# The first expert layer's tail is computed inside the linear-attention block, among its first chunk's projections

### What is the reference?

```python
x = x + diff_attention(layernorm(x))
x = x + ffn(layernorm(x))                 # "m1": 8 experts, 2 per token
x = x + decay_attention(layernorm(x))     # the block that the change fills
x = x + ffn(layernorm(x))                 # "m2": the same experts again

# decay_attention: b=2, n=1024, D=128, H=16 heads of 64
q, k, v = elu(x@Wq)+1, elu(x@Wk)+1, x@Wv
a = sigmoid(x@Wa + ba + 2)                # one decay per token and head
S = a*S + k v^T ; z = a*z + k             # over the sequence
out = (q.S) / (q.z + 1e-6) ; return out @ Wo

# ffn: scores = softmax(x@router_w.T), best 2, weights normalised
out = sum_e w_e * (silu(x@wg_e) * (x@wu_e)) @ wd_e
```

### What was edited?

Where the tail is computed.

- The sums, moments, normalised rows, transposes and decay logits leave the expert block; the decay block now begins with them. TensorE does the first chunk's keys, values and queries between the quarters.
- GpSimd adds the second expert's rows of quarters 1 to 3 and normalises the last quarter; VectorE makes the first chunk's minima and value copies, which ScalarE made.
- Eight instead of four heads of chunk 0 take their decay rows from PSUM. `ln(ez + 1)` is one instruction with a bias.
- `GB` and the normalised rows lie over the gate and up weights in `W3`. These weights, 4 MB, are read again from DRAM in four parts, ahead of the loads of decay rows for chunks 10 to 13.
- The weights of the decay block are loaded from slot `SLOTS - 12` on instead of after the results.
- Far fewer `unread_products` stand between the quarters.

```diff
@@ moe, sync @@
-                    sp.wait_ge(xt_done, SLOTS)
+                    sp.wait_ge(xt_done, SLOTS - 12)
                     follow["load_first"](sp)
                 results_in(sp, 0)
-                sp.wait_ge(gathered[NQ - 1][0], 16)
-                prefetch(sp)
@@ moe, tensor @@
                 if follow is not None:
                     output_weights()
                     unread_products(26)
-                    for t in range(NT):
-                        pe.wait_ge(weighted, t + 1)
-                        unread_products(2)
-                    for q in range(NQ):
-                        rows_turn(q)
-                        if q:
-                            decay_logits(q - 1)
-                        if q < NQ - 1:
-                            unread_products(4)
-                    decay_logits(NQ - 1)
-                    unread_products(8)
@@ decay_attention, sync @@
+                    if t in (10, 11, 12, 13):
+                        front["load_again"](sp, t - 10)
@@ decay_attention, tensor @@
+                unread_products(12)
+                pe.wait_ge(weighted, TQ)
+                unread_products(18)
+                rows_turn(0)
+                unread_products(4)
                 pe.wait_ge(w_loaded, 16 * 3)
                 keys(0, 0)
...
                 first_values_of(0)
...
+                rows_turn(1)
+                decay_logits(0)
+                decay_logits(1)
+                unread_products(4)
+                rows_turn(2)
+                decay_logits(2)
+                unread_products(6)
+                first_keys_turn(0)
+                first_queries(0)
+                first_keys_turn(1)
+                rows_turn(3)
+                pe.wait_ge(elu_done, 2)
+                first_queries(1)
+                decay_logits(3)
                 pe.wait_ge(kt_copied, 2)
                 first_values_of(1)
+                unread_products(6)
+                pe.wait_ge(const_d, 5)
+                pe.wait_ge(lab_ready, 1)
+                pe.wait_ge(last_turned_copied, 1)
+                rows_of_first(0)
+                pe.wait_ge(v_done, 1)
+                decays_summed()
+                pe.wait_ge(lab_ready, 2)
+                rows_of_first(1)
+                rows_of_decays()
                 pe.wait_ge(lt_copied, 1)
                 pe.wait_ge(expd_done, 1)
                 scores(0, 0, 0)
@@ decay_attention, scalar @@
+                weigh_results(0)
+                weigh_results(1)
+                weigh_results(2)
+                deviations(0, quarter(0), 1)
+                weigh_results(3)
+                rows(0)
+                turned_copy(0)
+                deviations(1, quarter(1), 2)
+                rows(1)
+                deviations(2, quarter(2), 3)
+                turned_copy(1)
+                rows(2)
+                turned_copy(2)
+                deviations(3, quarter(3), 4)
+                nc.scalar.activation(gone[:], ident[:, 0:1], ACT.Exp)
+                first_exp(0)
+                first_exp(1)
+                first_kt_copy(0)
+                first_kt_copy(1)
+                first_exp(2)
+                first_exp(3)
+                decays()
+                first_exp_decay(0)
+                factors()
+                first_exp_decay(1)
                 step(0, 0)
@@ decay_attention, gpsimd @@
                 constants()
+                for q in range(1, NQ):
+                    add_second(q)
+                x_copy(0, 0)
+                x_copy(1, 1)
+                last_quarter()
                 mask(0, 0)
```

More of the change, by code:

```diff
@@ L1389, in weigh @@
                                              scale=wts[:, 1, TQ * q + t:TQ * q + t + 1]).then_inc(weighted, 1)
[L1391 to L1405, removed]
                 if follow is None:
@@ L1540, in _ @@
                 y_copy(SLOTS - 1)
[L1542 to L1559, removed]
+                for q in range(NQ if follow is None else 0):
                     dve.wait_ge(gathered[q][0], 16)
@@ L1569, in _, with decay_attention @@
                       .then_inc(summed, 1)
[L1570 to L1585, removed]
-                    nc.vector.scalar_tensor_tensor(out=mz[:], in0=zz[:], scalar=-1.0, in1=zz[:], op0=ALU.mult, op1=ALU.min)
-                    nc.vector.tensor_tensor(route["LX"][:], zr[:, :, 16:], sd[:].unsqueeze(2).to_broadcast([P, NT, E]), ALU.mult)
-def decay_attention(nc, X, ident, weights, LR, norm, route, XNT, zz, mz):
+def decay_attention(nc, X, ident, weights, LR, norm, route, front):
+    NQ, TQ = 4, 4
+    XNT, GB, gathered, wts, WAX, ba, XN = (front[k] for k in ("XNT", "GB", "gathered", "wts", "WAX", "ba", "XN"))
     NT, CPS, D, H, DH = 16, 8, 128, 16, 64
-    HP, HG = H // 2, 4
+    HP, HG = H // 2, 8
     VW = DH + 1
@@ L1632, in decay_attention, with quarter @@
         O = sb("O", [P, 2, H, VW])
-        ez, lz, rem = (O[:].rearrange("p b h v -> p (b h v)")[:, m * NT * H:(m + 1) * NT * H]
-                               .rearrange("p (t h) -> p t h", h=H) for m in range(3))
+        zz, mz, ez, lz, rem = (sb(n, [P, NT, H]) for n in ("zz", "mz", "ez", "lz", "rem"))
+        rstd, shift, gone = sb("rstd", [P, NT]), sb("shift", [P, NT]), sb("gone", [P, 1])
+        sd, mv, stats = norm["sd"], norm["mv"], norm["stats"]
+        HE = H + E
+        def quarter(q):
+            return slice(TQ * q, TQ * q + TQ)
         rd = sb("rd", [P, H])
@@ L1735, in keys_turn, with rows_turn, decay_logits, rows_of_first @@
                     last.then_inc(kt_done, 1)
+                def rows_turn(q):
+                    if q >= 2:
+                        pe.wait_ge(turned_copied, q - 1)
+                    for j in range(TQ):
+                        if q < NQ - 1:
+                            pe.wait_ge(rows_ready, TQ * q + j + 1)
+                        else:
+                            pe.wait_ge(last_rows, j + 1)
+                        last = nc.tensor.transpose(ROWS_TURNED[q][:, j * P:(j + 1) * P], XN[:, TQ * q + j, :], ident[:])
+                    last.then_inc(rows_turned, 1)
+                def decay_logits(q):
+                    if q < NQ - 1:
+                        pe.wait_ge(turned_copied, q + 1)
+                    else:
+                        pe.wait_ge(last_turned_copied, 1)
+                    for t in range(TQ * q, TQ * q + TQ):
+                        last = nc.tensor.matmul(ZP[:, t * HE:(t + 1) * HE], XNT[:, t * P:(t + 1) * P], WAX[:],
+                                                start=True, stop=True)
+                    if q == NQ - 1:
+                        last.then_inc(z_done, 1)
+                def rows_of_first(g):
+                    for h in range(4):
+                        last = nc.tensor.matmul(LR0[g][:, h * P:(h + 1) * P], laB[:, 4 * g + h], triu[:], start=True, stop=True)
+                    last.then_inc(rows_done, 1)
+                def decays_summed():
+                    laf = la[:].rearrange("p t h -> p (t h)")
+                    nc.tensor.matmul(LP, triu[:], laf, start=True, stop=True)
+                    nc.tensor.matmul(LTOT, ones[:], laf, start=True, stop=True).then_inc(l_done, 1)
+                def rows_of_decays():
+                    pe.wait_ge(l_ready, 1)
+                    for g in range(2):
+                        last = nc.tensor.transpose(LTP[:, g * P:(g + 1) * P],
+                                                   L[:, CPS * g:CPS * g + CPS].rearrange("p t h -> p (t h)"), ident[:])
+                    last.then_inc(lt_done, 1)
                 def outputs_turn(t, c):
@@ L1799, in within_chunk @@
                 def within_chunk(t, b, i):
+                    if t == 0 and i == 0:
+                        pe.wait_ge(expd_done, 2)
                     pe.wait_ge(w_done, t * 4 + (i + 1))
@@ L1873, in first_queries, with unread_products, first_keys_turn @@
                     last.then_inc(proj_done, 1)
+                def unread_products(count):
+                    for _ in range(count):
+                        nc.tensor.transpose(OI[:, 0:P], ident[:], ident[:])
+                def first_keys_turn(c):
+                    pe.wait_ge(elu_done, c + 1)
+                    if c:
+                        pe.wait_ge(kt_copied, 1)
+                    for j in range(4):
+                        hp = 4 * c + j
+                        last = nc.tensor.transpose(TR[:, j], Kn[:, 0, hp * P:(hp + 1) * P], ident[:])
+                    last.then_inc(kt_done, 1)
@@ L1881, in _ @@
-                pe.wait_ge(lab_ready, 1)
-                for h in range(HG):
-                    last = nc.tensor.matmul(LR0[:, h * P:(h + 1) * P], laB[:, h], triu[:], start=True, stop=True)
-                last.then_inc(rows_done, 1)
-                pe.wait_ge(l_ready, 1)
-                for g in range(2):
-                    last = nc.tensor.transpose(LTP[:, g * P:(g + 1) * P],
-                                               L[:, 8 * g:8 * g + 8].rearrange("p t h -> p (t h)"), ident[:])
```

(143 more changed lines are left out.)

209 lines of the change are left out of this document (104 added, 105 removed).

### Where does the old version spend its time?

The page is one execution under the profiler, slowest core; times in us unless marked ns, Lnnn a source line. Parts: engine busy times, 40 slices in busy tenths (PEclk is TensorE's granted clock), DMA queues, the critical chain, the costliest instruction groups (busy, mean ns, idle before and its releaser), DMA issues. The chain is left out here.

```text
span 1097.4 us, 27259 instructions
## 1 busy us (share of the span) xinstructions
PE 989.4 (90%) x10416; PEld 673.7 (61%) x10416; DVE 750.2 (68%) x1515; ACT 747.7 (68%) x1513; POOL 430.8 (39%) x573
## 2 busy tenths in 40 slices
PE   5989999999999999964999988999999999589993
PEld 3333333333333333553999975787878878579993
DVE  6789999999999998885333354667666676733333
ACT  4647888888888887634666557776777768456663
POOL 3652221222211122223667403555555553267751
PEclk9878999999999999995999978999999999889997
DMA  2234211111111110061111232221212211111114
GB/s 73 75 91 125 61 31 31 32 45 46 31 31 31 31 32 2 32 201 53 50 47 49 53 134 73 78 75 44 78 41 78 75 43 41 39 42 48 50 42 127
DMA packets 40038, 64.73 MB, mean 59 GB/s; under 512 B 10024, under 2 KB 21032, under 8 KB 37992
## 3 DMA queue, kind: packets, MB, share of 16 engines
q1 hardware_dynamic: 31736, 50.14, 14.3%
q0 software_dynamic: 4992, 10.23, 3.5%
q10 hardware_dynamic: 3184, 2.63, 0.7%
HBM read 47.86 MB, written 14.68 MB: 57 GB/s over the span
## 5 line engine op out<-in xcount | busy, mean ns | idle before, releaser
L803 ACT ACTIVATE PB<-S 128x512 f32<-128x512 f32 x576 | 307.9, 597 | 72.3 <-PE S L609 67.5
L915 DVE TENSOR_REDUCE mx<-S 128x2 f32<-128x1024 f32 (+1 forms) x192 | 207.5, 1127 | 8.6 <-PE S L595 8.6
L871 POOL TENSOR_SCALAR_AFFINE_SELECT PB<-PB 128x512 f32<-128x512 f32 x128 | 79.0, 635 | 307.9 <-ACT PB L803 307.8
L644 PE MATMUL PV<-PB,VP 128*32 128x256 f32 (+2 forms) x2432 | 178.2, 380 | 0.0
L1527 DVE TENSOR_TENSOR m_hs<-m_gs,m_UP 128x512 f32<-128x512 f32 x78 | 53.6, 688 | 158.6 <-ACT m_gs L1363 156.4
L609 PE MATMUL S<-W 50*128 50x512 bf16 (+3 forms) x768 | 124.2, 329 | 4.9 <-ACT PB L803 4.2
L595 PE MATMUL S<-W 48*128 48x512 bf16 (+3 forms) x640 | 94.9, 327 | 13.1 <-DVE mx L911 4.9
L1204 POOL DMA_INDIRECT yd_rows<-m_ys,m_target x78 | 76.6, 982 | 59.1 <-DVE m_ys L1534 59.1
L644 PEld LDWEIGHTS PV<-PB,VP 128*32 128x32 f32 x2432 | 51.7, 108 | 69.3 <-issue 59.3
L1198 POOL DMA_INDIRECT m_xs<-xn_rows,m_source x78 | 75.8, 971 | 45.9 <-issue 23.2
L595 PEld LDWEIGHTS S<-W 48*128 48x128 bf16 x640 | 26.9, 94 | 108.8 <-issue 42.7
(11 more groups left out here) (328 smaller groups left out, 1915.7 us busy)
## 6 DMA issues: line engine op xcount, KB each, us to landing
d_LQ<-l_rows SPq DMA_DIRECT2D x15, 1024.0 KB, 4.9
W<-qk_parts SPq DMA_DIRECT2D x210, 32.0 KB
qk_parts<-OT SPq DMA_DIRECT2D x24, 256.0 KB, 3.0
W<-qk_parts SPq DMA_DIRECT2D x30, 96.0 KB
W<-in_L_ffn_w_gate SPq DMA_DIRECT2D x1, 2048.0 KB, 9.4
W<-in_L_ffn_w_up SPq DMA_DIRECT2D x1, 2048.0 KB, 14.4
xn_rows<-m_XN SPq DMA_DIRECT2D x8, 256.0 KB, 2.3
m_GB<-yd_rows SPq DMA_DIRECT2D x8, 256.0 KB, 5.7
```

What stands on the lines that cost most here:

```text
L644: ins = nc.tensor.matmul(PV[32 * u:32 * u + 32, shift + col:shift + end], VP[:, g, kb, u // 2, :], PB[:, slot, col:end], start=(kb == 0 an ...
L803: nc.scalar.activation(PB[:, j % NPB, :], S2[:, j % 3, :], ACT.Exp, scale=SC).then_inc(exp_done, 1)
L871: nc.gpsimd.affine_select(out=tri, in_=tri, compare_op=ALU.is_ge, fill=0.0, base=0, pattern=[[0, U], [1, P]], channel_multiplier=-1).then_ ...
L915: nc.vector.reduce_max(mx[:, g % 2, c, :, heads[0], qb], S1[:, b, :, 0:w], AX.X)\
```

### How fast was the old version?

| | |
|---|---|
| time, median of 3 | 1089.85 us (1088.95 to 1095.23) |
| profiled execution | 1099.23 us, span 1097.4 us |
| mean granted TensorE clock | 0.949 |
| TensorE matmul busy | 989.4 us (90%) |
| VectorE busy | 750.2 us (68%) |
| ScalarE busy | 747.7 us (68%) |
| GpSimd busy | 430.8 us (39%) |

### Faster or slower?

Change in run time: +0.41%.

| | before | after |
|---|---|---|
| time, median | 1090.48 us (1088.4 to 1095.4, 42 runs) | 1095.68 us (1092.16 to 1099.52, 42 runs) |
| ratio, 95% interval | | 1.0041 (1.0031 to 1.005) |
| span of the profiled execution | 1097.4 us | 1095.8 us |

The change costs 5.2 us. The two profiled executions do not show it in their spans: the expert layer's first scatter starts at 524.59 us in the one of before and at 517.71 us here, 6.9 us apart ahead of the tail, and the same start varies from 517.35 to 524.41 us among the nine traces of the changed kernel and its relatives. From the first to the last scatter it is 104.3 us in every trace.

The account below looks back on a forecast made before the run. One dependent chain of 40.3 us, from expert results to chunk 0's first masked product, was taken as the bound; gains of 6.5 us at high clock and 0 to 1 at low mixed to 3.5: 1086.3 us, range 1081 to 1091.5.

Parts of the forecast that it names:

- The engines' meeting falls under the wait for the results: Expert block's end between logits and logarithms: its meeting of engines, about 1.5 us, would be hidden by the result wait.
- The projections in TensorE's queue: Between the quarters: ScalarE waits behind them for turned quarters; logits at about 658 at high clock, about 664 at low.
- 7.5 to 8 us behind the logarithms: From logarithms to chunk 0's first masked product: sums, rows, two groups of exponentials and factors remain, 4.5 us less.
- The way to the other side: Clock falls earlier, at the first quarter; projections double, chunk 0 begins at the low clock: 3 us slower, 1093 us.
- The reload of 4 MB: Outside the dependent chain, in a stretch where transfers have slack: the only new work there, given no cost.

### Why was the prediction wrong?

The prediction was 1086.3 us, 3.5 us faster; the kernel became 5.2 us slower, 1095.68 us.

**The main cause.** In the tail of the first expert layer the change adds more to the dependent chain than it takes away. From the issue of the result loads to chunk 0's first masked product (TensorE's product of values and masked scores, with which the chunk steps begin) it was 44.6 and 43.1 us in two executions before, and 49.3 and 48.0 us in two after. By means of the two: the first use of the results is 2.1 us later, the first quarter's normalisation 1.8 us longer, the logits another 4.7 us later; the end of the expert block behind the logits is saved for 1.8 us, and chunk 0's work behind the logarithms for 2.0 us. That is 4.8 us in all, of which 1.0 us comes back between chunk 0's first and second group of masked products; 1.4 us of the measured 5.2 are not accounted for. With GpSimd's additions and last quarter back on VectorE, more idle-time products (transposes that feed nothing) on TensorE, and the exponential table loaded early (and the square-root table too, which alone did nothing), the time was 1090.85 us, ratio 0.9992 (0.9974 to 1.001): the loss is gone. So the loss sat in what these parts touch, the clock among it. The shares of the parts are read from single traces; the timed runs of the parts alone, ratios 1.0025 to 1.0042, don't separate them, and no run took back the later first use.

**"The engines' meeting falls under the wait for the results": the step that failed first.** The meeting behind the logits did go, and from logits to logarithms it is 3.2 us instead of 5.0. But the new block begins 6.0 us after the issue of the result loads, and VectorE had used them after 4.0 to 4.3 us. The sum priced the meeting at 1.5 us and saw it hidden; here it is not, and it costs 2.1 us. Moving ScalarE's last table load forward, and TensorE's last 26 idle-time products out of the block, left the first use at 6.24 us. The start followed GpSimd's last scatter by 7.38 us and the issue of the result loads by 5.98 us in each trace; which of the two holds it is open. Before the change the tail itself stood in this time.

**The work moved to GpSimd: left out of the sum.** The prediction gave neither the additions nor the last quarter a cost, and no reason for it. VectorE waited for GpSimd's first addition (1.04 and 0.37 us), and then its four products took 3.19 and 3.15 us beside the next two additions instead of 1.11. With this work back on VectorE they took 1.11 us, and from first use to first shift (the last small step ahead of the normalised rows) it was 5.2 us instead of 7.6 and 6.9. The Trainium skill, "SBUF — State Buffer", section "SBUF: two separate sides", says that VectorE and GpSimd share a pair of ports under an exclusive lock, and that VectorE's instructions with two inputs in SBUF need it against a GpSimd instruction that reads SBUF; both kinds meet here. By that rule, the trace agrees: 1.11 us alone, 3.19 us together. The last quarter's rows took 3.14 us on GpSimd instead of 1.11, but they were ready at 654.5 us and their turns began at 657.2, so they held nothing. How much of the first quarter's 1.8 us reaches the logits no pair of runs at like clock shows.

**The projections in TensorE's queue: right mechanism, right about the clock's part, wrong odds.** The forecast had the logits about 26.7 us after the issue of the loads at a high clock and 32.7 us at a low one. Measured: 30.6 us where more idle-time products kept the clock at 1.00, and 35.3 and 34.9 us after the change, where the keys took 3.75 us. Of the 3.9 us that are missing at the high clock, 2.0 are the later first use and 1.5 the longer way from there to the first shift; 0.4 us lie behind it. At the low clock the logits were another 2.4 us later than forecast. The forecast mixed high and low about evenly; in both traces of the change the clock was 0.50 at the key projections, after stretches with few products: TensorE was busy 1.16 and 1.77 of 5 us. The clock did not fall sooner after the issue of the loads than before the change (15.6 and 15.5 us, against 15.3 and 16.2); the work was later, so that the keys met it.

**"7.5 to 8 us behind the logarithms": mis-sized.** It took 10.8 and 9.8 us, against 12.6 and 12.0 before, so 2.0 us were saved and not 4.5. Two terms were missing. The sums came at the low clock (4.7 and 4.5 us from logarithms to negated sums; 3.0 us at 1.00). And the count has no load of the exponential table: before the change it ran while the sums were made, but now it stands behind the wait for the negated sums, 1.28 us. With both mended it took 7.1 us, so the rest of the count was good. The Trainium skill, "ScalarE: Activation LUTs", section "What ACT_TABLE_LOAD costs", gives 1283 ns for the load and 1380 ns for a drain with it. The trace agrees with the load alone: early, it took 1.28 us out of the chain, and no drain showed: another load of this table started 0.02 us after the activation ahead of it had ended, and the next activation 0.01 us after the load.

**The way to the other side** named an earlier fall of the clock, with every projection ahead of the last quarter doubled, for 1093 us. It happened in part: keys, values and half of the queries came at the low clock (3.75, 1.76 and 1.91 us), the other half of the queries at the high one (1.06 us). The first two points came on top.

**Is the interleaving itself the fault?** Not by what was tried. With the projections behind the logits the logits came 4.9 us earlier, but the first masked product only 0.3 and 1.6 us earlier than in the two traces of the change, and the timed median was 1097.95 us, ratio 1.0068 (1.0044 to 1.0092): not faster.

**The reload of 4 MB** was rightly given nothing: from the second group of masked products to the last it is 261.86 and 261.88 us before, 261.89 and 261.86 us after.

**Still open.** What holds the block until 7.38 us after GpSimd's last scatter and 5.98 us after the issue of the result loads. And how long the tail of before is in its shorter executions: both of its traces are long ones (1099.23 and 1097.14 us for a median of 1090.48). The kernel with the four parts mended took as long as before with a stretch of 41.8 us, traced at 1090.59 us, which makes 43 to 44.6 us look too long for a usual execution of before.

### What carries over to other kernels?

When a block's end is moved ahead of a wait in order to hide it, measure how soon the next block can begin after the last scatter and the issue of the loads, and not only after the last compute instructions; a block end that was covered so far has never shown its length. Work handed to GpSimd is not free for VectorE if both read two tensors in SBUF: its price is VectorE's stretched instruction, and it is read by the duration of the same row with and without. A chain through TensorE's queue is to be costed at the clock that it meets at its own place in the new order, not at the mean of the two. And an unusually long execution is a poor stand-in for the median when a few microseconds are to be explained.

### What did the runs show of the hardware?

- The next block began 7.38 us after GpSimd's last scatter instruction and 5.98 us after the issue of the result loads, in nine traces, with ScalarE's and TensorE's ends moved by 1.5 and 2.9 us.
- Four VectorE products with two SBUF inputs: 1.11 us alone, 3.08 to 3.23 us beside GpSimd's additions of 128x512 (1.3 us each). GpSimd's four normalised rows took 3.14 us, VectorE's 1.11 us.
- The granted clock fell to 0.50 and rose again several times within the 50 us after the change, while before it stayed at 0.50 for 20 and 17 us in one piece. With one and the same code, mean clocks from 0.953 to 0.962 went with 1098.2 to 1093.2 us, so one trace can't stand for a kernel where its time is decided by some microseconds of low clock.
